# Routed experts of a graph layer: from every expert on every row to blocks of 256 rows of one expert

**Profiler page.** The page is one execution under the profiler, slowest core; times in us unless marked ns, Lnnn a source line. Parts: engine busy times, 40 slices in busy tenths (PEclk is TensorE's granted clock), DMA queues, the critical chain, the costliest instruction groups (busy, mean ns, idle before and its releaser), DMA issues.

```text
span 3223.1 us, 37326 instructions
## 1 busy us (share of the span) xinstructions
PE 2822.3 (88%) x11661; PEld 1979.4 (61%) x11661; DVE 2047.1 (64%) x3577; ACT 1071.3 (33%) x1730; POOL 1282.1 (40%) x1065
## 2 busy tenths in 40 slices
PE   4589898995699984999999999999999999999998
PEld 3466676663466652666666666666666666666666
DVE  5688888884689985565555565555655555655542
ACT  1356656563122231332222232222322223322222
POOL 1267777775466665122213222223222122222131
PEclk7799999997899996999999999999999999999999
DMA  9934444454898952011010111000111001110100
GB/s 372 355 82 105 93 103 101 93 132 77 212 230 230 229 157 60 13 39 39 26 38 13 38 38 38 25 25 26 38 38 38 25 13 38 38 38 26 38 1 26
DMA packets 186645, 269.77 MB, mean 84 GB/s; under 512 B 64998, under 2 KB 65126, under 8 KB 186456
## 3 DMA queue, kind: packets, MB, share of 16 engines
q1 hardware_dynamic: 135128, 227.32, 24.9%
q0 software_dynamic: 51456, 41.69, 6.9%
HBM read 164.35 MB, written 104.36 MB: 83 GB/s over the span
## 4 chain that ended last, share of the span: by engine, by line
PE 52%; DVE 7%; issue 2%; ACT 0%; DVEq 0%
PE bank L111 12%; PE bank L112 12%; PE bank L113 12%; PE bank L1574 9%; PE bank L1566 3%; PE bank L1558 2%; PE bank L1497 1%; DVE gates L1781 1%; DVE rest L1786 1%; DVE parts L1785 1%; DVE w_v L1821 1%; PE bank L1548 1%; DVE place L1777 0%; DVE zn_lo L1736 0%; DVE parts L1787 0%
## 5 line engine op out<-in xcount | busy, mean ns | idle before, releaser
L1466 POOL TENSOR_TENSOR halves<-hid,halves 128x500 fp32r<-128x500 f32 x160 | 200.4, 1252 | 935.6 <-ACT halves L1684 935.6
L1828 DVE TENSOR_TENSOR hid<-hid,bank 128x500 f32<-128x500 f32 x160 | 108.0, 675 | 433.4 <-PE bank L1558 433.4
L111 PE MATMUL bank<-w_lo,halves 128*125 128x512 f32 (+1 forms) x720 | 344.7, 479 | 0.0
L1684 ACT ACTIVATE halves<-hid 128x500 fp32r<-128x500 f32 x160 | 99.3, 621 | 706.8 <-DVE hid L1828 706.8
L1574 PE MATMUL bank<-kvp,qz 128*125 128x512 f32 x640 | 298.2, 609 | 7.1 <-DVE qz L1798 4.8
L111 PE MATMUL bank<-x_lo,w_hi 128*128 128x500 f32 (+1 forms) x720 | 296.5, 412 | 1.4 <-DVE x_lo L1743 1.4
L112 PE MATMUL bank<-x_hi,w_lo 128*128 128x500 f32 (+1 forms) x720 | 292.2, 406 | 0.0
L113 PE MATMUL bank<-x_hi,w_hi 128*128 128x500 f32 (+1 forms) x720 | 290.5, 403 | 0.0
L112 PE MATMUL bank<-w_hi,halves 128*125 128x512 f32 (+1 forms) x720 | 283.5, 394 | 0.0
L113 PE MATMUL bank<-w_hi,halves 128*125 128x512 f32 (+1 forms) x720 | 283.4, 394 | 0.0
L1796 DVE RECIPROCAL rden<-bank 128x500 f32<-128x500 f32 x80 | 262.6, 3283 | 31.0 <-PE bank L1566 31.0
(11 more groups left out here) (334 smaller groups left out, 6830.6 us busy)
## 6 DMA issues: line engine op xcount, KB each, us to landing
agg<-zeros SPq DMA_DIRECT2D x32, 1300.0 KB, 16.3
mean<-agg SPq DMA_DIRECT2D x20, 910.0 KB
xn<-in_x SPq DMA_DIRECT2D x20, 896.0 KB
u<-in_x SPq DMA_DIRECT2D x20, 896.0 KB
u_dram<-u SPq DMA_DIRECT2D x20, 896.0 KB
w_proj<-in_x SPq DMA_DIRECT2D x20, 896.0 KB
z<-u_dram SPq DMA_DIRECT2D x20, 896.0 KB
out<-z SPq DMA_DIRECT2D x20, 896.0 KB
```

Of the source, the lines that this page charges most:

```text
L111: pe.matmul(out, weights[0], moving[1], start=first, stop=False)
L1466: pool.tensor_tensor(gated_lo[0:rows, n % 2, :], whole, gated_hi[0:rows, n % 2, :].bitcast(F32), ALU.subtract).then_inc(s_gl, 1)
L1684: act.activation(gated_hi[0:rows, n % 2, :], whole, ACT.Copy).then_inc(s_gh, 1)
L1828: dve.tensor_tensor(hid[:, n % 2, :], hid[:, n % 2, :], bank[6][:, 0:G], ALU.mult).then_inc(s_hm, 1)
```

**Old kernel.**

| quantity | value |
|---|---|
| time of the profiled execution | 3224.84 us |
| its span, first to last instruction | 3223.1 us |
| mean granted clock of TensorE | 0.942 |
| busy TensorE, VectorE, ScalarE, GpSimd | 2822.3, 2047.1, 1071.3, 1282.1 us |
| share of TensorE in the chain that ended last | 52% of the span |
| first and last matmul of the mix in the last stage start at | 1273.5 and 3142.3 us |
| bytes moved in the whole execution | 269.77 MB |

**Computes.**

```python
def _bank_residual(x2, Wr, br, W1, b1, W2, b2):
    logits = x2 @ Wr + br
    probs = jax.nn.softmax(logits, axis=-1)
    expert = jnp.argmax(probs, axis=-1)
    gate = jnp.take_along_axis(probs, expert[:, None], axis=-1)[:, 0]
    ...
    keep = pos < CAP
    slot = expert.astype(jnp.int32) * CAP + jnp.minimum(pos, CAP - 1)
    ...
    h = jax.nn.gelu(jnp.einsum('ecd,edf->ecf', buf, W1) + b1[:, None, :], approximate=False)
    out = jnp.einsum('ecf,efd->ecd', h, W2) + b2[:, None, :]
    y = out.reshape(e * CAP, d)[slot]
    return y * (gate * keep.astype(x2.dtype))[:, None]
...
shared = jax.nn.gelu(x2 @ Ws1 + bs1, approximate=False) @ Ws2 + bs2
y = shared
y = y + _bank_residual(x2, Wr_sp, br_sp, W1_sp, b1_sp, W2_sp, b2_sp)
y = y + _bank_residual(x2, Wr_fq, br_fq, W1_fq, b1_fq, W2_fq, b2_fq)
...
x = x + _L0_gnn_ref(xn[...]) + _L0_mix_ref(xn[None], ...)[0]
x = x + _L0_ffn_ref(_layernorm(x, axis=-1)[None], ...)[0]
```

**Change tried.** The last stage keeps the front half, the router, and the shared network. The router now also computes for each row a place in two DRAM buffers, one per bank, in which the rows of one expert lie together (two experts share a region and fill it from its two ends). Indirect DMAs from GpSimd write each normalised row, with its gate and its target, to those places: 2,064 bytes a row for bank sp, 4,112 bytes a row for bank fq, which also holds the residual. The ends of the regions are filled with zeros by 18 transfers from an earlier stage. The division of the mix computes its reciprocal once for 8 heads and spreads it over the partitions by matmuls; before it was computed four times for 128 partitions.

A new short stage, after the last group, computes a table from the counts of rows: for each of 48 blocks per bank the expert, the first row, and a mask of the rows that belong to the block. It also loads and splits the second weights. Then two loops of 48 blocks, one for each bank, read 256 rows at an address held in a register, turn them, apply the one expert, and write the gated results back by indirect DMA: bank sp adds them to the rows of bank fq in DRAM, bank fq writes the final rows. A loop keeps four input buffers, and two buffers of results and of targets.

The core of the diff (the table's arithmetic, the loads of weights and the renamed buffers are left out):

```diff
-FC = 9
+SIDE = FF + EB
+WIDE = D + 4
+PAIR = 2 * D + 4
+HALF = PAIR // 2
+BLOCK = 256
+BLOCKS = 48
+BANK_ROWS = EXPERTS // 2 * N
+NOWHERE = 1 << 20
+ROUND = 12582912.0
 
...
+                    for at in ends:
+                        to = sp_rows[at:at + BLOCK, :].rearrange("(p t) w -> p t w", t=2)
+                        sp.dma_start(to, zeros[:, :, 0:WIDE].broadcast_to([P, 2, WIDE])).then_inc(s_prefill, 16)
+                    for at in ends + [BANK_ROWS, BANK_ROWS + BLOCK]:
+                        to = fq_halves[2 * at:2 * at + 2 * BLOCK, :].rearrange("(p t) w -> p t w", t=4)
+                        sp.dma_start(to, zeros[:, :, 0:HALF].broadcast_to([P, 4, HALF])).then_inc(s_prefill, 16)
...
+                    def scatter_sp(b, par):
+                        if isinstance(b, int) and b == 0:
+                            pool.wait_ge(s_prefill, 16 * (2 * EXPERTS + 2))
+                        pool.wait_ge(s_slot, b + 1)
+                        settle(pool, s_past_pool)
+                        for j in range(C):
+                            pool.indirect_dma_start(
+                                out=sp_rows, in_=rows[par][0:R, j, 0:WIDE], in_offset=None,
+                                out_offset=bass.IndirectOffsetOnAxis(ap=slot_i[par][0:R, j, 0:1], axis=0),
+                            ).then_inc(s_sc[par], 16)
+
+                    def scatter_fq(b, par):
+                        for j in range(C):
+                            pool.wait_ge(s_o, b * C + j + 1)
+                            settle(pool, s_past_pool)
+                            pool.indirect_dma_start(
+                                out=fq_rows, in_=rows[par][0:R, j, 4:4 + PAIR], in_offset=None,
+                                out_offset=bass.IndirectOffsetOnAxis(ap=slot_i[par][0:R, j, 1:2], axis=0),
+                            ).then_inc(s_sc[par], 16)
 
                     def step(i, par, half, front, back):
...
+                    def den(i, back):
+                        if back:
+                            pe.wait_ge(s_xl, i * KC)
+                        for f in range(KC):
+                            pe.wait_ge(s_qp, i * KC + f + 1)
+                            m = pe.matmul(bank[6][0:ATT_HEADS, 0:G], ks8[:, f, :], qz[:, f, :], start=(f == 0), stop=(f == KC - 1))
+                        m.then_inc(s_den, 1)
 
...
+                    def spread(i, f, back):
+                        to = bank[6 - f % 2][:, 0:G]
+                        if f == 0:
+                            pe.wait_ge(s_dl, i + 1)
+                        if f == 1 and back:
+                            pe.wait_ge(s_slot, i)
+                        if f >= 2:
+                            pe.wait_ge(s_qz, i * KC + f - 1)
+                        pe.matmul(to, heads[:, f, :], den_lo[:, :], start=True, stop=False)
+                        pe.matmul(to, heads[:, f, :], den_hi[:, :], start=False, stop=True).then_inc(s_bb, 1)
 
                     def mix(i, j):
...
+                    def outputs(b, j):
+                        if j == 0:
+                            pe.wait_ge(s_gl, b + 1)
+                        if j >= 2:
+                            pe.wait_ge(s_o, b * C + j - 1)
+                        at = slice(j * R, j * R + R)
+                        split_product(pe, bank[4 + 3 * (j % 2)][0:R, :], (sh_hi[0:FF + 1, at], sh_lo[0:FF + 1, at]),
+                                      (w2s_hi[0:FF + 1, :], w2s_lo[0:FF + 1, :]), True, True).then_inc(s_out, 1)
+
...
+                        ch.mark(dve.tensor_scalar(slot_i[par][0:R, :, :], pairs[2], float(last), None, ALU.add))
+                        ch.mark(dve.tensor_scalar(rows[par][0:R, :, 0].bitcast(I32), pairs[2][:, :, 1], 2.0, float(2 * last + 1), ALU.mult, ALU.add))
+                        ch.link(dve.tensor_copy(rows[par][0:R, :, WIDE].bitcast(I32), token[0:R, :]))
+                        dve.tensor_scalar(token[0:R, :], token[0:R, :], float(G), None, ALU.add).then_inc(s_slot, 1)
+
+                    def inverse_den(i):
+                        dve.wait_ge(s_den, i + 1)
+                        wait(dve, s_dl, i)
+                        dve.reciprocal(den_r, bank[6][0:ATT_HEADS, 0:G]).then_inc(s_rd, 1)
+
+                    def low_den(i):
+                        dve.wait_ge(s_dh, i + 1)
+                        wait(dve, s_bb, i * KC)
+                        dve.tensor_tensor(den_lo[:, :], den_r, den_hi[:, :].bitcast(F32), ALU.subtract).then_inc(s_dl, 1)
 
                     def divide(i, f):
...
+                    def x_out(ch, i, j, par):
                         dve.wait_ge(s_mix, i * C + j + 1)
                         dve.wait_ge(s_base, i * C + j + 1)
-                        dve.tensor_tensor(z[par][0:R, j, :], bank[7][0:R, :], z[par][0:R, j, :], ALU.add).then_inc(s_xp, 1)
+                        dve.tensor_tensor(z_of(par, j), bank[6 - j % 2][0:R, :], z_of(par, j), ALU.add).then_inc(s_xp, 1)
...
+            def blocks(eng, step):
+
+                for k in range(4):
+                    step(k, k, 0)
+                with eng.Fori(1, BLOCKS // 4) as q:
+                    for r in range(4):
+                        step(q * 4 + r, r, q)
+                for k in range(BLOCKS, BLOCKS + 2):
+                    step(k, k % 4, k // 4)
...
+            def expert_bank(kb):
+                wide, at_x, at_note = (WIDE, 4, 0) if kb == 0 else (PAIR, 0, D)
+                source = sp_rows if kb == 0 else fq_rows
+                once, twice = kb * BLOCKS, 2 * kb * BLOCKS
+                landed_in, landed_add = 16 * (BLOCKS // 4) * kb, 16 * BLOCKS * kb
...
+
+                with nc.Block() as block:
+                    @block.sync
+                    def _(sp):
+                        def step(k, r, q):
+                            if there(k):
+                                wait(sp, s_ysum, twice + 2 * (k - 3) if not isinstance(k, int) or k >= 4 else 0)
+                                row = sp.value_load(tables[0:1, 0, kb, bass.ds(k, 1)], min_val=0, max_val=BANK_ROWS - BLOCK)
+                                sp.dma_start(rooms[r][:, 0:2 * wide], source[bass.ds(row, BLOCK), :].rearrange("(p t) w -> p (t w)", t=2)).then_inc(s_in[r], 16)
+                        blocks(sp, step)
+
+                    @block.gpsimd
+                    def _(pool):
+                        def step(k, r, q):
+                            par = r % 2
+                            if there(k - 2):
+                                pool.wait_ge(s_where, once + k - 1)
+                                for n in range(2):
+                                    pool.wait_ge(s_ysum, twice + 2 * (k - 2) + n + 1)
+                                    settle(pool, s_past_pool)
+                                    to = bass.IndirectOffsetOnAxis(ap=where[par][:, n:n + 1], axis=0)
+                                    if kb == 0:
+                                        pool.indirect_dma_start(out=fq_halves, in_=ysum[par][:, n, :], in_offset=None,
+                                                                compute_op=ALU.add, out_offset=to).then_inc(s_add[par], 16)
+                                    else:
+                                        pool.indirect_dma_start(out=out, in_=ysum[par][:, n, 0:D], in_offset=None,
+                                                                out_offset=to, bounds_check=N - 1,
+                                                                oob_is_err=False).then_inc(s_add[par], 16)
+                        blocks(pool, step)
+                        for k in range(2):
+                            pool.wait_ge(s_add[k], landed_add + 16 * BLOCKS)
+
+                    @block.tensor
...
+                        def turn(k, r, q):
+                            pe.wait_ge(s_in[r], landed_in + 16 * (q + 1))
+                            for h in range(2):
+                                wait(pe, s_lo, twice + 2 * (k - 1) + h + 1)
+                                for c in range(2):
+                                    for n in range(2):
+                                        at = at_x + (2 * h + c) * P
+                                        m = pe.transpose(bank[h][:, c * BLOCK + n * P:c * BLOCK + n * P + P],
+                                                         ring[r][:, n, at:at + P], ident[:, :])
+                                m.then_inc(s_t, 1)
+
+                        def hidden(k, par):
+                            pe.wait_ge(s_lo, twice + 2 * (k + 1))
+                            pe.wait_ge(s_w1, once + k + 1)
+                            wait(pe, s_gelu, once + k - 1)
+                            hi, lo = turned(par)
+                            w1 = w1_now[par][:, :].rearrange("p (h c f) -> p h c f", h=2, c=KC)
+                            for c in range(KC):
+                                m = split_product(pe, bank[2 + par][0:FF, 0:BLOCK], (w1[:, 0, c, :], w1[:, 1, c, :]),
```

(172 more changed lines are left out.)

706 lines of the change are left out of this document (378 added, 328 removed).

**Effect.** The kernel now needs 5.1% less time.

The changed kernel takes 3,061.3 us (median of 4 runs, 3,055.79 to 3,069.64) against 3,225.39 us before: a ratio of 0.9492 with a 95% interval of 0.9468 to 0.9516. It is faster by 5.1%, where a slower kernel was forecast. The profiled execution took 3,069.64 us, its span is 3,067.9 us and its mean granted clock 0.865. It moves 447.59 MB, where the kernel before moved 269.77.

A forecast was written before the change was run, and what follows sets the result against it. TensorE bounds the old last stage; afterwards each group's chain and the blocks' scatter landings and reads do. Terms of 1,290, 25, 1,175, 70 and 770 us give slightly under 3,330; forecast 3,300 us, slower, range 3,020 to 3,600.

The forecast's parts named there:

- 48 us of TensorE time off a group of 97: Last stage: 96 hidden and 96 output matmuls removed per group, at an estimated 0.25 us each, save 48 us.
- its chain, 57 us: Each group: turning x2, router, one reciprocal, division, mix and layer norm in sequence bound the step at about 57 us.
- the 45 and 40 that were forecast: Each group after the change: TensorE busy near 45 us, VectorE near 40 us.
- the landing of the scatter two blocks back: Block loops: a new target waits for it; 2.0 us on GpSimd, landing after 9.1, some 14 us per two blocks.
- reads take 8 to 10 us: Block loops: reads of 0.5 and 1 MB, competing with scatters at 103 to 194 GB/s, can need 8 to 10 us.
- a block at 8 us and all 96 at 770 us: Added block loops: 8 us a block on average, 770 us, against 5 to 6 us of engine work a block.
- the prediction's own sum: Whole kernel: 1,290 us before the stage, 25, 1,175, 70 and 770, slightly under 3,330 us.
- start of the last stage, with the zero fill: Everything before the last stage's groups: 1,290 us, plus 25 us for filling 15 MB with zeros.
- groups and drain: Last stage: 20 groups at about 57 us and the drain take about 1,175 us, a gain of 750.
- table and other serial parts: Between the loops: drain, table and weight splitting, run serially, add 70 us.
- The zero fill of 15 MB: Earlier stage: the fill falls into a stretch already 81% DMA-busy and costs 25 us.
- The way named as the strongest to the other side: Faster outcome: groups pipeline to 52 us, blocks reach the engines' 6 us, ending at 3,040 us; chance of faster 0.41.

**Why the prediction was wrong.**

**The outcome and its main cause.** The forecast was 3,300 us and slower; the kernel takes 3,061.3 us and is 5.1% faster, inside the stated range of 3,020 to 3,600 us but in the other direction. With each row run through two experts instead of sixteen, and these moved out of the groups, the 20 groups fell from 1,989 to 1,132 us, and the table and the two loops of 48 blocks cost 696 us of the 857 us won. But the experts' matmuls alone are not what won it. With the routed experts simply left out, the old group order still took 2,877.6 us, 350 us less than before: about 81 us a group instead of 97. That would not have paid for the blocks. The rest came from the chain of steps inside a group, which the same change rewrote. With the reciprocal done four times in each group as before and the next rows turned at the start of a group again, the changed kernel took 3,399.6 us, 338 us more, and 5% slower than the kernel before; the two alone cost 138 and 148 us. So the kernel is faster because the change removed the matmuls and also shortened the chain that had hidden behind them. What the shorter chain alone is worth, with all experts still there, no run shows.

**The chain of a group: the size nearly right, the reason half right.** The prediction took 48 us of TensorE time off a group of 97 and then set the group by its chain, 57 us. Measured were 53.9 us, with TensorE busy for 46 and VectorE for 38 us of them, close to the 45 and 40 that were forecast. That TensorE came so close is partly luck: the prediction took its clock as unchanged, but it fell from 0.97 to 0.87, and a matmul took 0.28 us of busy time where it took 0.24 before. The prediction also let a group shrink to its new chain as soon as the matmuls go. Without experts the old order shows that only 16 us of the group go: TensorE was 92% busy, but under the expert work lay a chain of work and waits of 81 us, at a clock that had fallen to 0.71. Of the 857 us, 507 are not explained by leaving out the experts, and some 170 of these remain after the two changes to the chain that were tried. The traces name two candidates, neither of them tried. TensorE waited 5 to 6 us a group before the gates are turned, in the kernel before as well (99.9 us in all), a step which the changed kernel no longer has. And without experts VectorE waited 179.3 us in all for the matmul before each of the four reciprocals; the added reciprocals had no matmul between them.

**The blocks: the step that failed.** The prediction let a new target wait for the landing of the scatter two blocks back, 14 us per two blocks, let reads take 8 to 10 us, and so put a block at 8 us and all 96 at 770 us. Measured were 6.12 and 6.75 us, 618 us. With the measured blocks in their place the prediction's own sum gives 3,178 us, faster; no other single term turns it. The wait for the scatters hardly existed: in 48 blocks of bank sp VectorE waited for them 5 times, 8.0 us in all, and once, 0.9 us, in bank fq. Its price in the prediction came from the scatter-add of an earlier stage, 2.0 us on GpSimd and 9.1 to the landing. Here GpSimd needed 1.55 and 0.98 us, and in the version with four reciprocals a group, whose block loops are the same, the scatters landed after 6.3 and 6.1 us. By estimate from these numbers the 14 us fall to about 10.7, 5.4 a block, which is under the measured pace. The reads were mis-sized too: at the 103 to 194 GB/s that the prediction names, the read of 516 KB takes 2.7 to 5.1 us and that of 1,028 KB 5.4 to 10.2, so 8 to 10 fits the larger alone, at the lower rate; measured were about 4.1 us in bank sp (6.2 us for one of its four buffers) and 6.0 us in bank fq.

What did set the bank fq loop was a wait that the prediction did not have, a read in a closed loop with the results that free its buffer. With the results moved ahead of the next turn the kernel took 3,040.1 us, the block fell to 6.2 us, and no engine waited for a transfer there. With the read cut from 6.0 to 4.6 us the kernel took 3,037.0 us, and the block fell by half of what the read lost. The pace of the bank sp loop did not move with the new order (6.1 us); what held it before, with 0.81 of the DMA engines' time taken there, stays open.

**The bookkeeping.** The sum, term by term, against the profiled execution (us):

| term | predicted | measured | how measured |
|---|---|---|---|
| start of the last stage, with the zero fill | 1,315 | 1,240 | first transpose of the stage |
| groups and drain | 1,175 | 1,132 | 1,240 to 2,372 |
| table and other serial parts | 70 | 78 | 2,372 to 2,401, and 49 us of starts and ends of the loops |
| blocks | 770 | 618 | 48 x (6.12 + 6.75) |
| sum | 3,330 | 3,068 | |

The terms add up to 3,330 us; the forecast took 30 us off without a reason. Of the 262 us by which the sum is too high the blocks are 152, the start 75 and the groups 43; the serial parts were 8 us too low. Some 55 us of the start are a plain mistake: the stage was taken to start at 1,290 us, while the old trace has its first mix at 1,273.5 and its first transpose at 1,234 us. The zero fill of 15 MB, priced at 25 us, shows as no more than the 6 us by which the stage starts later. The way named as the strongest to the other side, groups of 52 us and blocks at the engines' 6 us for 3,040 us, is close to what happened in both paces, and in its total partly by luck: worked out with the same sum it holds the late start, 75 us too high, against groups, blocks and serial parts that come out about 107 us too low.

**What to carry to other kernels.**

A busy engine is not the whole price of a stage: take its work out and time what is left, here 81 of 97 us (part of it a slower clock), before the saving is counted. When work that filled waits goes, shorten the chain under it in the same change, or the waits come to light. A prefetch buffer helps only as far as its release does not wait, through the order of an engine's program, for a later read; with four buffers here every second read stood in the open, and another order of the same work took 0.55 us off a block of 6.75.

**What the runs showed of the hardware.**

- A reciprocal on VectorE cost the same on few partitions as on many: 3.27 us for 8 x 500 (partitions x elements) and 3.28 us for 128 x 500, against 0.20 us for 125 x 8 and 0.68 us for a product of 128 x 500.
- Taking matmuls away slowed those that stayed. In the old group order the granted clock fell from 0.97 to 0.71 when the experts were left out, and TensorE was busy for 205 instead of 277 of 300 us. Sixteen transposes then took 3.59 us after an idle gap of 4.2 us; the same sixteen took 1.91 us in the changed kernel, where matmuls ran right up to them: the two levels of 1.2 and 2.4 GHz. The Trainium skill, in the page "TensorE: Matmul & The Clock Gate", Part 1 ("The HAM clock gate"), says that a gate sets this clock by how busy TensorE has lately been; the trace agrees, with the clock at 0.71 where TensorE was busy for 205 of 300 us and at 0.97 where it was busy for 277.
- GpSimd's profiled time for an indirect DMA of 125 or 128 rows was 1.18 to 1.20 us (plain, 2,064 and 4,112 bytes a row), 1.55 us (with addition) and 0.98 us (to the output), while the scatter-add of the earlier stage took 2.01 us in the same execution (medians).
- A read of half as many bytes was not half as long: 6.0 us for 1,028 KB in stretches of 8,224 bytes, 4.6 us for 516 KB in stretches of 2,064 bytes.
